# Fused middle stage of a transformer layer: order of the split in the projection loop, routing counts on TensorE, routing scans, table entries on ScalarE, and where the first expert weights are loaded

### What is the reference?

```python
def _L0_ffn_ref(hidden_states, gate_w, expert_bias, w_gate, w_up, w_down, sw_gate, sw_up, sw_down):
    x = hidden_states.reshape(-1, H)
    logits = x.astype(jnp.float32) @ gate_w.T
    scores = jax.nn.sigmoid(logits)
    _, topk_idx = lax.top_k(scores + expert_bias[None, :], TOP_K)
    topk_w = jnp.take_along_axis(scores, topk_idx, axis=-1)
    topk_w = topk_w / jnp.sum(topk_w, axis=-1, keepdims=True)
    combine = zeros((T, E)).at[arange(T)[:, None], topk_idx].set(topk_w)
    def step(acc, ws):
        wg, wu, wd, cw = ws
        return (acc + cw[:, None] * _swiglu_ffn(x, wg, wu, wd), None)
    routed, _ = lax.scan(step, jnp.zeros_like(x), (w_gate, w_up, w_down, combine.T))
    shared = _swiglu_ffn(x, sw_gate, sw_up, sw_down)
    return (routed + shared).reshape(orig_shape)

x = _layernorm(x + _L0_attn_ref(x, ...))
x = _layernorm(x + _L0_xattn_ref(x, ctx, pos, pos, ...) )   # ... @ Wout + bout
x = _layernorm(x + _L0_ffn_ref(x, ...))
```

### Which lines change?

- Projection loop: VectorE splits the next tile ahead of the addition of this tile, not behind its statistics.
- Around the last tiles TensorE turns tiles 14 and 15 and computes the last router product one hidden part earlier.
- Counts and running counts over the tiles come from TensorE: one accumulation of 18 matmuls in the type fp32r into one bank, in place of two fp32 matmuls and a doubling sum on VectorE. The sums over the experts are scan instructions. The weights are normalised once for all tiles.
- Entries: ScalarE makes them with nine scaled copies for each tile, in place of one product on GpSimd. One-hot matrices have four buffers in place of two.
- The order of the shared expert's parts, tables and additions is rearranged.
- The first expert's weights, and the second's gate and up weights, are loaded within the fused stage, and the first gather is issued ahead of the making of the identity matrix.

```diff
-        score, biased, chosen, weight, slot, total, psum_a, psum_b, left = (late(NT, E) for _ in range(9))
-        in_half = [late(TOPK, HALVES) for _ in range(2)]
-        entry = late(NT, TOPK, 3)
+        score, biased, weight, slot, order, left = (late(NT, E) for _ in range(6))
+        in_half = [late(TOPK, HALVES) for _ in range(PLACES)]
...
-        at_place = [xh[:, MK + i, 0:W].rearrange("p (k s) -> p k s", k=TOPK) for i in range(2)]
+        at_place = [xh[:, MK + i % 2, i // 2 * W:(i // 2 + 1) * W].rearrange("p (k s) -> p k s", k=TOPK) for i in range(PLACES)]
...
-        ident, ones, epsilon = sb("ident5", [P, P]), sb("ones5", [P, P]), sb("epsilon", [P, 1])
+        ident, epsilon = sb("ident5", [P, P]), sb("epsilon", [P, 1])
+        ones, before_r, flags = sb("ones5", [P, P], F32R), sb("before", [P, P], F32R), sb("flags", [P, NT + 1, E], F32R)
+        chosen, resets = flags[:, 0:NT].bitcast(F32), sb("resets", [P, NT, E])
...
-        p_within, p_total = banks[:, 7, 0:NT * E], banks[:, 7, NT * E:2 * NT * E]
+        p_count = banks[:, 4, 0:(NT + 1) * E].rearrange("p (t e) -> p t e", e=E)
...
+            sp.wait_ge(owned, 1)
+            first, second = (sp.value_load(owner[0:1, j:j + 1], min_val=0, max_val=E) for j in range(2))
+            sp.wait_ge(wo_lo, HK)
+            sp.dma_start(weights.gu[0], w_gu[bass.ds(first, 1)].squeeze(0)).then_inc(weights.gu_landed[0], 16)
+            sp.wait_ge(dn_lo, 1)
+            sp.dma_start(weights.dn[0], w_down[bass.ds(first, 1)].squeeze(0)).then_inc(weights.dn_landed[0], 16)
+            sp.wait_ge(gu_lo, 1)
+            sp.dma_start(weights.gu[1], w_gu[bass.ds(second, 1)].squeeze(0)).then_inc(weights.gu_landed[1], 16)
...
-            hid_split(0)
-            hid_split(1)
-            for t in range(NT):
-
-                if t in (4, 8):
-                    hid_split(t // TPB + 1)
-                i = t % 2
-                pool.wait_ge(onehot, t + 1)
-                wait(pool, tabled, t - 1)
-                pool.tensor_tensor(valued[i][:, :, :, :], in_half[i][:, :, :].unsqueeze(2).to_broadcast([P, TOPK, 3, HALVES]),
-                                   entry[:, t].unsqueeze(3).to_broadcast([P, TOPK, 3, HALVES]), ALU.mult).then_inc(entered, 1)
+            for c in range(NBLK):
...
-            for c in range(NBLK):
+
+            def silu_part(c, m):
+                act.wait_ge(hidden, 2 * MK * c + 2 * m + 1)
+
+                wait(act, gated, MK * (c - 1) + m + 1)
+                act.activation(silu[:, m], banks[:, 2 * m], ACT.Silu).then_inc(silued, 1)
+
...
+            def enter(t):
+
+                half, to = in_half[t % PLACES], valued[t % 2]
+                act.wait_ge(onehot, t + 1)
+                act.wait_ge(weighted, 2)
+                wait(act, tabled, t - 1)
+                act.activation(to[:, :, 0], half, ACT.Copy, scale=token1[:, t:t + 1])
+                for k in range(TOPK):
+                    act.activation(to[:, k, 1], half[:, k], ACT.Copy, scale=weight_kh[:, k, t:t + 1].bitcast(F32))
+                    ins = act.activation(to[:, k, 2], half[:, k], ACT.Copy, scale=weight_l[:, k, t:t + 1])
+                ins.then_inc(entered, 1)
+
+            silu_part(0, 0)
+            silu_part(0, 1)
+            hid_split(0)
+            silu_part(1, 0)
+            silu_part(1, 1)
+            enter(0)
+            hid_split(1)
+            enter(1)
+            silu_part(2, 0)
+            enter(2)
+            silu_part(2, 1)
+            enter(3)
+            hid_split(2)
+            enter(4)
+            silu_part(3, 0)
+            enter(5)
+            enter(6)
+            silu_part(3, 1)
+            enter(7)
+            hid_split(3)
+            for t in range(8, NT):
+                enter(t)
 
...
-                dve.tensor_tensor(chosen[:, part], left[:, part], biased[:, part], ALU.not_equal).then_inc(flags_ready, 1)
+                dve.tensor_tensor(flags[:, part], left[:, part], biased[:, part], ALU.not_equal).then_inc(flags_ready, 1)
                 dve.wait_ge(flags_ready, number)
-                step(dve.tensor_tensor(weight[:, part], chosen[:, part], score[:, part], ALU.mult))
-                step(dve.tensor_reduce(wsum[:, part], weight[:, part], AX.X, ALU.add))
-                step(dve.reciprocal(wsum[:, part], wsum[:, part]))
-                step(dve.tensor_tensor(weight[:, part], weight[:, part], wsum[:, part].unsqueeze(2).to_broadcast(shape), ALU.mult))
-
-            def number(part, count):
-                dve.tensor_copy(total[:, part], chosen[:, part]).then_inc(chosen_ready, 1)
-                dve.wait_ge(chosen_ready, count)
-                order = prefix_sums(step, dve, total[:, part], psum_a[:, part], E)
+
+            def number(part):
+
+                def line(ap):
+                    return ap[:, part].rearrange("p t e -> p (t e)")
+
+                step(dve.tensor_tensor_scan(line(order), line(resets), line(chosen), 0.0, ALU.mult, ALU.add))
                 for k in range(TOPK):
-                    ins = dve.scalar_tensor_tensor(out=picked[:, k, part], in0=order, scalar=float(k + 1), in1=chosen[:, part],
+                    ins = dve.scalar_tensor_tensor(out=picked[:, k, part], in0=order[:, part], scalar=float(k + 1), in1=chosen[:, part],
                                                    op0=ALU.is_equal, op1=ALU.mult)
                 step(ins)
 
+            def weigh():
+                step(dve.tensor_tensor(weight, chosen, score, ALU.mult))
+                step(dve.tensor_reduce(wsum[:, :], weight, AX.X, ALU.add))
+                step(dve.reciprocal(wsum[:, :], wsum[:, :]))
+                step(dve.tensor_tensor(weight, weight, wsum[:, :].unsqueeze(2).to_broadcast([P, NT, E]), ALU.mult))
+                pick(weight, weight_k)
+                dve.tensor_copy(weight_kh[:, :, :], weight_k).then_inc(weighted, 1)
+                dve.wait_ge(weighted, 1)
+                dve.tensor_tensor(weight_l, weight_k, weight_kh[:, :, :].bitcast(F32), ALU.subtract).then_inc(weighted, 1)
+
             def pick(value, out):
-                step(dve.tensor_tensor(product_, picked, value[:, :, :].unsqueeze(1).to_broadcast([P, TOPK, NT, E]), ALU.mult))
-                step(dve.tensor_reduce(out[:, :, :], product_, AX.X, ALU.add))
...
+
+            def place():
 
                 dve.wait_ge(counted, 1)
-                step(dve.tensor_copy(total[:, :, :].rearrange("p t e -> p (t e)"), p_total))
-                step(dve.tensor_copy(psum_b[:, :, :], total[:, :, :]))
-                return prefix_sums(step, dve, psum_b[:, :, :].rearrange("p t e -> p e t"), psum_a[:, :, :].rearrange("p t e -> p e t"), NT)
...
+                step(dve.tensor_scalar(ntiles[:, :], p_count[:, NT], 1.0 / SLOTS, 0.5 - 0.5 / SLOTS, ALU.mult, ALU.add))
                 step(dve.tensor_scalar(ntiles[:, :], ntiles[:, :], ROUND, None, ALU.add))
-                step(dve.tensor_scalar(ntiles[:, :], ntiles[:, :], -ROUND, None, ALU.add))
-                step(dve.tensor_copy(ends[:, :], ntiles[:, :]))
-                end = prefix_sums(step, dve, ends[:, :], ends_b[:, :], E)
-
-                step(dve.tensor_tensor(base[:, :], end, ntiles[:, :], ALU.subtract))
-                step(dve.tensor_scalar(base[:, :], base[:, :], float(SLOTS), None, ALU.mult))
-                step(dve.tensor_tensor(slot[:, :, :], upto.rearrange("p e t -> p t e"), total[:, :, :], ALU.subtract))
-                step(dve.tensor_tensor(slot[:, :, :], slot[:, :, :], base[:, :].unsqueeze(1).to_broadcast([P, NT, E]), ALU.add))
-                dve.tensor_tensor(slot[:, :, :], p_within.rearrange("p (t e) -> p t e", e=E), slot[:, :, :], ALU.add).then_inc(counts_read, 1)
+                step(dve.tensor_scalar(ntiles[:, :], ntiles[:, :], -ROUND, float(SLOTS), ALU.add, ALU.mult))
...
-                step(dve.tensor_tensor(passed[:, :, :], seq[0:1, 0:TILES].unsqueeze(2).to_broadcast([1, TILES, E]),
-                                       end[0:1, :].unsqueeze(1).to_broadcast([1, TILES, E]), ALU.is_ge))
-                step(dve.tensor_reduce(owner_f[:, :], passed[:, :, :], AX.X, ALU.add))
-                dve.tensor_copy(owner[:, :], owner_f[:, :])
-
-            def enter():
                 pick(slot, slot_k)
...
+                step(dve.scalar_tensor_tensor(out=place_k, in0=half_k, scalar=-float(P), in1=slot_k, op0=ALU.mult, op1=ALU.add))
+
+            def own():
+
+                step(dve.tensor_scalar(tile_ends[0:1, :], ends[0:1, :], 1.0 / SLOTS, None, ALU.mult))
+                step(dve.tensor_tensor(passed, seq[0:1, 0:TILES].unsqueeze(2).to_broadcast([1, TILES, E]),
+                                       tile_ends[0:1, :].unsqueeze(1).to_broadcast([1, TILES, E]), ALU.is_ge))
+                step(dve.tensor_reduce(owner_f[:, :], passed, AX.X, ALU.add))
+                dve.tensor_copy(owner[:, :], owner_f[:, :]).then_inc(owned, 1)
 
             def one_hots(t):
 
-                i = t % 2
-
-                wait(dve, tabled, t - 1)
```

(229 more changed lines are left out.)

31 lines of the change are left out of this document (17 added, 14 removed).

### What does the profiler show before the change?

One profiled execution on the slowest core, in us unless ns is written; L12 is line 12 of the kernel. 1 busy time (PEld: TensorE's weight loads), 2 busy tenths in 40 slices (PEclk: granted clock), 3 DMA queues, 4 the chain that ended last, 5 costly groups with the idle time before them and its releaser, 6 DMA issues. The chain is left out here.

```text
span 1818.8 us, 29880 instructions
## 1 busy us (share of the span) xinstructions
PE 1609.0 (88%) x11042; PEld 1401.1 (77%) x11042; DVE 1325.2 (73%) x2309; ACT 792.2 (44%) x1170; POOL 739.2 (41%) x621
## 2 busy tenths in 40 slices
PE   7999999999899869789999987887499999999980
PEld 6988888889889757567777755666389999999970
DVE  6777777776776679678888865665777777777756
ACT  4333323333333233258888873221055555555530
POOL 5333223222322145623333351013647777777750
PEclk9999999999999979879999998998799999999995
DMA  6201001000000020000000003101289999999977
GB/s 231 82 1 36 24 1 35 24 1 1 1 1 1 1 67 21 6 7 2 1 25 2 25 13 132 47 24 47 96 261 281 283 282 280 279 287 273 283 160 280
DMA packets 63591, 177.43 MB, mean 98 GB/s; under 512 B 6240, under 2 KB 20704, under 8 KB 55904
## 3 DMA queue, kind: packets, MB, share of 16 engines
q1 hardware_dynamic: 42400, 126.31, 19.5%
q0 software_dynamic: 21056, 49.30, 12.7%
HBM read 133.64 MB, written 41.94 MB: 97 GB/s over the span
## 5 line engine op out<-in xcount | busy, mean ns | idle before, releaser
L1039 DVE TENSOR_REDUCE top<-banks 128x2 f32<-128x512 f32 x256 | 164.8, 686 | 31.8 <-PE banks L1123 29.0
L228 POOL TENSOR_TENSOR ql<-feat,qh 128x512 fp32r<-128x512 f32 x64 | 93.1, 1454 | 212.4 <-ACT qh L295 212.4
L995 ACT ACTIVATE probs<-banks 128x512 f32<-128x512 f32 x256 | 150.1, 603 | 42.0 <-PE banks L1131 41.2
L1845 POOL DMA_INDIRECT sums_first<-result,target x47 | 109.2, 2324 | 102.7 <-DVE result L1922 87.4
L443 PE MATMUL banks<-xl,wh 128*128 128x256 f32 x512 | 148.9, 291 | 0.0
L443 PE MATMUL banks<-xh,wl 128*128 128x256 f32 x512 | 145.7, 285 | 0.0
L443 PE MATMUL banks<-xh,wh 128*128 128x256 f32 x512 | 145.5, 284 | 0.0
L1905 DVE TENSOR_TENSOR gu_l<-Q,gu_h 128x2048 fp32r<-128x2048 f32 x47 | 107.6, 2290 | 35.5 <-ACT gu_h L1864 35.5
L1131 PE MATMUL banks<-qT,kT 128*128 128x256 f32 x512 | 115.5, 308 | 17.8 <-ACT probs L995 17.8
L1864 ACT CAST gu_h<-Q 128x2048 fp32r<-128x2048 f32 x47 | 89.4, 1902 | 84.1 <-DMA Q<-in_w_gu 83.9
L224 POOL TENSOR_TENSOR kvs<-ykv,kvs 128x512 fp32r<-128x512 f32 x32 | 38.3, 1196 | 199.8 <-ACT kvs L282 199.8
(11 more groups left out here) (343 smaller groups left out, 5294.7 us busy)
## 6 DMA issues: line engine op xcount, KB each, us to landing
Q<-in_w_gu SPq DMA_DIRECT2D x47, 1024.0 KB, 8.5
Q<-in_w_down SPq DMA_DIRECT2D x47, 512.0 KB, 6.0
w_raw<-in_w_qkv SPq DMA_DIRECT2D x12, 512.0 KB, 5.7
sums_second<-x2l SPq DMA_DIRECT2D x1, 4352.0 KB, 13.7
x_raw<-in_x_cols SPq DMA_DIRECT2D x8, 512.0 KB, 4.7
wo_raw<-in_w_attn_out SPq DMA_DIRECT2D x4, 1024.0 KB, 7.2
X<-in_x_tok SPq DMA_DIRECT2D x1, 4096.0 KB, 14.7
x_rows<-X SPq DMA_DIRECT2D x4, 1024.0 KB, 4.3
```

The source lines that it names most:

```text
L228: pool.tensor_tensor(ql[:, 2 * i:2 * i + 2], feat[:, 2 * i:2 * i + 2], qh[:, 2 * i:2 * i + 2].bitcast(F32), ALU.subtract).then_inc(q_lo, 1)
L995: act.activation(probs[h][:, :, :], p_shift[h % 2], ACT.Exp).then_inc(exped, 1)
L1039: dve.tensor_reduce(top[n % 2][:, :, h], p_raw[h % 2], AX.X, ALU.max).then_inc(maxed, 1)
L1845: pool.indirect_dma_start(sums[u], bass.IndirectOffsetOnAxis(target[:, c:c + 1], 0), result[j % 2][:, u], None, compute_op=ALU.add).then_i ...
```

### How long did it take before?

| | us |
|---|---|
| median of three runs | 1824.43 (1822.21 to 1825.07) |
| the profiled execution, time | 1820.72 |
| its span in the trace | 1818.8 |
| projection loop: first matmul of tile 1 starts / addition of tile 15 starts | 1102.12 / 1184.22 |
| experts chosen, last flags written (VectorE) | 1202.93 |
| first one-hot matrix starts (VectorE) | 1233.02 |
| last table read, fused stage's last instruction | 1309.46 |
| first gate matmul of `routed_experts` | 1324.13 |

### What was expected?

Waits between the engines, not any engine's rate, were taken to set the time. Savings of 12 us, 2.5 us, 29 us and 4.5 us sum to 48 us: 1824.4 becomes 1776 us, range 1762 to 1796.

### Faster or slower?

Run time went down by 2.5%.

The changed kernel takes 1778.53 us (median of four, 1777.99 to 1780.16) against 1824.75 us for the kernel before in the same session: the ratio is 0.9751 (95% interval 0.9738 to 0.9763), 46.2 us less. Forecast were 1776 us, range 1762 to 1796. The profiled execution took 1777.99 us, its span 1776.2 us.

What follows compares the result with a forecast made beforehand.

Steps and rivals of the forecast that it cites:

- Projection loop: Projection loop: with the split ahead, VectorE's chain bounds a tile at about 4.5 us; 0.8 us on some 15 tiles, 12 us.
- the reading that waits and not rates set the time there: Where the change acts: waits between engines set the time, not any engine's rate, nearly all in series with the routed stage.
- Last tiles turned one hidden part earlier: End of the projection loop: last tiles and turns of 14 and 15 one hidden part earlier save 2.5 us.
- Fused stage: Fused stage: of 35 us of TensorE's idle time, including 13.94 us waiting for VectorE's numbering chain, 29 us come back.
- nearly all of TensorE's idle time could be taken back: Fused stage: of 35 us of idle time on TensorE, 29 us are taken back and the rest stays.
- the nine copies make about 2.5 us for a tile: Fused stage: nine ScalarE copies at 0.2 to 0.3 us each, a little over TensorE's down tile and table.
- Start of the routed stage: Routed stage's start: TensorE waits 12.27 us for first rows queued beside first weights; weights landed and gather first save 4.5 us.

### Why the prediction's time was right and three of its steps were not

The kernel took 1778.5 us, 46.2 us less than before (1824.75 us); 1776 us was forecast. **The main cause of the gain is that TensorE no longer waits for VectorE in two places: the projection loop, where putting one order back cost 18.0 us, and the routing, where putting one chain back cost 9.7 us.** In the projection loop the split of the next tile now stands ahead of the addition, and putting that order back alone cost 18.0 us in the loop and brought the kernel to 1797.7 us. In the routing, the stretch from choosing the experts to the first one-hot matrix fell from 40.2 to 22.7 us; putting the old numbering chain back alone cost 7.6 us there and 2.2 us behind, and brought the kernel to 1789.7 us. These two runs show 27.7 of the 44.9 us that the stretches lost; the rest is less firmly placed, as said at the end of this part. After the change TensorE is busy for 22.70 of 22.70 us and 33.09 of 33.10 us in the two windows from the start of choosing, at a granted clock of 1.00; before, it was idle for 28 of 110 us (1190 to 1300) at 0.87 and 0.90. So the reading that waits and not rates set the time there was right. The sum hides three steps that missed in opposite directions, by 6.1 us one way and by 3.6 and 5.9 us the other; that the total came within 3 us is in part luck.

**Projection loop: 12 us forecast, 18.1 us measured. Mechanism right, size too small.** The forecast was that with the split ahead of the addition VectorE's own chain bounds a tile at about 4.5 us; it is 4.32 us (1121.58 to 1125.90), since successive instructions on VectorE start some 0.1 us before the record of the one ahead ends (the split starts at 1125.30, lasts 0.68 us, and the addition starts at 1125.90). That is 1.0 us and not 0.8 us for a plain tile. The rest was in tiles that the forecast had not looked at: one period's rows were taken for all, but the first tiles took 5.4, 6.8 and 5.4 us before and 3.3, 3.3 and 5.4 us after, 5.7 us for three tiles.

**Last tiles turned one hidden part earlier: 2.5 us forecast, 2.8 us measured.** The size was right; no run put this order back alone.

**Fused stage: 29 us forecast, 25.4 us measured (17.5 us numbering, 7.9 us tables).** That nearly all of TensorE's idle time could be taken back was right for the first two thirds of the stage; at the end TensorE is idle for 10.8 of 33 us. The step that failed is the sentence that the nine copies make about 2.5 us for a tile and so a little over TensorE's work. The copies do take that (2.62 us when nothing else holds them), but the changed kernel spends 3.39 us on a tile, more than the 3.16 us of before: ScalarE's copies for a tile need its one-hot matrix, and on VectorE that stood behind the addition of the tile before, which waits for TensorE's down tile, which TensorE does behind an earlier table, which waits for that table's copies on ScalarE: a ring. With the one-hot matrices made two tiles ahead, the stretch fell by 4.7 us and the tile to 2.62 us. With that the fused stage would have given 30.1 us, over the forecast of 29 us, though the stretch behind gave 0.8 us of it back. Moving the entries from GpSimd to ScalarE was worth 2.0 us of the stretches, with the entries put back alone. One-hot matrices slowed beside GpSimd's product (2.18 us in the kernel before against 0.68 us) looked costlier than they were: with the product back on GpSimd they took 0.83 to 0.85 us in the last tiles, and a tile took 3.16 us as before.

The Trainium skill, "ScalarE: Activation LUTs", section "What ACT_TABLE_LOAD costs", gives 186 ns + 0.833 ns for each element, 93 ns more for a pointer operand and an overlap of 93 ns back to back; for 94 elements with a pointer scale that makes an estimate of 357 ns, and 264 ns from start to start. The trace agrees: 0.36 us, and 0.26 us from start to start.

**Start of the routed stage: 4.5 us less forecast, 1.4 us more measured. Wrong.** The step was: the first rows queue beside the first weights, so with these loaded early the rows come sooner. The rows do suffer from loads, but loading early only moved other loads there. With the first weights at hand, ScalarE and VectorE split them at once; that freed a buffer, and the third expert's 1 MB load was issued at 1270.52, while the first rows were still on their way, behind 512 KB of down weights at 1266.84. Holding both loads until the rows had landed took 2.4 us off this stretch (15.8 to 13.4 us, one execution). And VectorE's split, 2.29 us long, now ran beside the issue of the gather's second half on GpSimd, which took 2.82 us instead of 0.96 us; holding the split too took off another 1.6 us, to 11.79 us. Last, the stage before ends later behind its last table: the last 1 MB store of the sums is issued at 1261.35, 3.3 us before the end of the last table's reading (1264.67), and such a store took 4.3 us, so the stage's end waits for it about a microsecond (ScalarE starts the next stage at 1266.13). In all seven traces with the changed stage ScalarE starts the next stage 4.76 to 4.78 us after this store's issue, but 1.4 to 2.1 us after the last table's reading: the store sets that start, and the last stretch grew to 16.6 and 16.7 us in two variants that left the routed stage as it is. Before, the last store was issued 8.9 us before the end of the reading. So the 1.4 us are 0.8 us ahead of the first gather (issued 2.22 us behind the reading instead of 1.41) and 0.6 us behind the issue of its second half (7.74 us to the first turn instead of 7.18).

The Trainium skill, "SBUF — State Buffer", section "Who interferes with whom", says that a VectorE instruction with two inputs in SBUF contends with a GpSimd instruction that reads SBUF, and that the one that starts second waits for the other to end. The second issue ended at 1271.18, 0.8 us behind VectorE's split, which had started 0.30 us ahead of it: the trace agrees. The same section infers that `tensor_tensor` doesn't hold up the writing of descriptors; the issue of this indirect gather is held up by one (2.82 us, and 0.96 us with the split held back). Whether the reading of its indices or the writing of its descriptors waits, no run here separates.

**What stays open.** Of the 17.5 us in the numbering stretch, 7.6 us are the old chain's instructions, shown by putting them back. The other 9.9 us are put down to what else was reordered: before, VectorE waited 4.95 us for counts that stood behind two hidden parts on TensorE, which themselves had waited 4.71 us for a product that VectorE did only after choosing; the second block's products stood inside the chain, with 1.2 us of waiting; and the weights were normalised and scaled at another place. These waits are in the trace of before and absent after (where VectorE waits 2.12 us for the router's scores instead), but no run separated them. Two more things lie in these 9.9 us. One is the clock: after the pause of 4.71 us the matmuls of 512 columns start 0.43 us apart instead of 0.23 us, 14 of them, while the granted clock is 0.50, which makes about 2.9 us of the 4.95 us (an estimate from these spacings). Over the fused stage before, 29 such matmuls ran so, about 6 us of TensorE's time; the chain put back alone also brings 13 of them back, behind its wait of 5.9 us. The other is VectorE beside GpSimd: two short instructions of the doubling sums took 1.24 and 1.21 us while GpSimd subtracted, and 0.16 and 0.17 us with GpSimd idle in the run with the chain put back:

```profile
1221.30 2.54 POOL L1342 TENSOR_TENSOR x2l<-Q,x2h 128x512 fp32r<-128x512 f32 x2 [12.54 <-ACT x2h L1420]
1221.38 1.24 DVE L1203 TENSOR_TENSOR ends_b<-ends 128x15 f32<-128x15 f32 x1
1222.65 1.21 DVE L1202 COPY ends<-ends_b 128x2 f32<-128x2 f32 x1
```

Of the 7.9 us in the tables' stretch, 2.2 us came back with the old chain and 1.6 us with the entries on GpSimd, beside a margin of 0.4 us; the rest, some 4 us, goes to the new order of the parts and the four one-hot buffers, which have no run of their own. Nor was the loading of the first weights within the fused stage put back alone.

### What carries over to other kernels?

- When an engine A waits on a split that engine B does behind its own post-processing, move the split ahead before anything else: here one exchange of two lines gave 18 of 45 us, more than all of the scans and matmul counts. Read more than one period, as the odd tiles at the start held a third of it.
- Freeing a resource starts the next transfer. Before a load is moved ahead, ask which load will now be in flight when the critical one is, and which engine will run beside the issue of an indirect transfer.
- When a chain over several engines is reordered, follow the ring from one item to the next; a buffer count of four is of no use if the producer stands behind the consumer's result in its own instruction order.

### What did the runs show of the hardware?

- The issue of one indirect gather of 128 rows on GpSimd takes 0.95 to 1.17 us, and 2.82 us beside a subtraction of 128x2048 on VectorE with both inputs in SBUF. With VectorE and the other queues quiet its rows are turned 3.7 us after the issue starts, beside the subtraction alone 5.3 us, and beside the subtraction with 1.5 MB of loads issued around it 7.7 us.
- A scan along the free axis of VectorE is cheap: 0.56 us for 128x192, 0.28 us for 128x64 and 0.19 us for 128x16, where the doubling sums took 2.1 us for 128x192 (copy included). The 19 matmuls in fp32r that make the counts and the running counts (1 + 2 + 16, not 18) hold TensorE for 2.1 us at full clock (1183.40 to 1185.47).
- A pause of 4.71 us on TensorE was followed by 14 matmuls of 512 columns 0.43 us apart at a granted clock of 0.50 (1.2 GHz), then 0.23 us apart at 1.00 (2.4 GHz).
